# The last batch's shrinkage in 1024-column instructions over pairs of PSUM banks

## What was changed

Every engine gets a function `last_shrink` that replaces the shrinkage of the last batch; all other stages stay. A step still handles 1024 product columns, but now as one instruction per elementwise operation over two neighbouring PSUM banks. Products use banks 0 to 3 in two pairs, transposes banks 4 and 5 in turn. The transposes lag the products by two steps and the field addition by three. The elementwise buffers are views of tiles that are idle at that time (`pix`, `img`, `mid`, `x1`), and the coefficients go through four buffers where there were two.

```diff
--- before.py
+++ after.py
@@ -67,12 +67,12 @@
     return s, logs
 
 
-def quads(eng, count, lags, step):
-
-    for j in range(4):
+def quads(eng, count, lags, step, size=4):
+
+    for j in range(size):
         step(0, j, [lag <= j for lag in range(lags + 1)])
     with eng.Fori(1, count) as q:
-        for j in range(4):
+        for j in range(size):
             step(q, j, [True] * (lags + 1))
     for j in range(lags):
         step(count, j, [lag > j for lag in range(lags + 1)])
@@ -101,7 +101,7 @@
             step(14, j, [j - lag < 8 for lag in range(lags + 1)], None, [])
 
 
-def timeline(eng, B, forward_stage, inverse_stage):
+def timeline(eng, B, forward_stage, inverse_stage, last_shrink):
 
     inverse_stage(-2, inv=False, mix=True)
     forward_stage(-1, fwd=True, shrink=False, gram=True)
@@ -111,7 +111,7 @@
         inverse_stage(b, inv=True, mix=True)
     forward_stage(B - 2, fwd=True, shrink=True, gram=False)
     inverse_stage(B - 2, inv=True, mix=False)
-    forward_stage(B - 1, fwd=False, shrink=True, gram=False)
+    last_shrink(B - 1)
     inverse_stage(B - 1, inv=True, mix=False)
 
 
@@ -165,7 +165,12 @@
         ps = ctx.enter_context(nc.psum_tensor("ps", [128, 8, 512], F32))
 
 
-        crows = [split_a[:].rearrange("p a b n -> p (a b n)").bitcast(F32), rows[:]]
+        crows = [split_a[:].rearrange("p a b n -> p (a b n)").bitcast(F32), rows[:],
+                 split_b[:].rearrange("p a b n -> p (a b n)").bitcast(F32), mag[:].rearrange("p b n -> p (b n)")]
+        wide_held = pix[:].rearrange("p b j n -> p b (j n)")
+        wide_mag = img[:].rearrange("p (b d) a n -> p b (d a n)", b=2)
+        wide_pair = mid[:].rearrange("p b a n -> p b (a n)")
+        wide_sgn = x1[:].rearrange("p b a n -> p (b a n)").bitcast(BF16).rearrange("p (b n) -> p b n", b=2)
         xrows = [pix[:, 0].rearrange("p j n -> p (j n)"), pix[:, 1].rearrange("p j n -> p (j n)"),
                  mag[:].rearrange("p b n -> p (b n)"), held[:].rearrange("p b n -> p (b n)")]
         staged = x1[:].rearrange("p a b n -> p a (b n)")
@@ -204,7 +209,7 @@
         dve_init, pe_init, act_init = sem("dve_init"), sem("pe_init"), sem("act_init")
         pix_in = [sem("pix_in0"), sem("pix_in1")]
         xrows_in = [sem(f"xrows_in{i}") for i in range(4)]
-        crows_in = [sem("crows_in0"), sem("crows_in1")]
+        crows_in = [sem(f"crows_in{i}") for i in range(4)]
         img_in = [sem(f"img_in{i}") for i in range(4)]
         ftab_in = [sem(f"ftab_in{i}") for i in range(4)]
         itab_in = [sem(f"itab_in{i}") for i in range(4)]
@@ -226,6 +231,10 @@
                                     "mm8", "res"))
 
         block = ctx.enter_context(nc.Block())
+
+        def pair_of_banks(d):
+
+            return ps[:, 2 * d:2 * d + 2, :].rearrange("p b n -> p (b n)")
 
         def window(f, c):
 
@@ -391,7 +400,20 @@
                         load_coef(0, 0, 0)
                         load_coef(0, 1, 1)
 
-            timeline(sp, B, forward_stage, inverse_stage)
+            def last_shrink(b):
+                sp.wait_ge(i_mm8, 64 * b + CR)
+                sp.nop(nofuse=True)
+                for buf in (2, 3):
+                    load_coef(b, buf, buf)
+                for j in range(4):
+                    inv_tables(j, j)
+                with sp.Fori(0, CHUNKS // 4 - 1) as kk:
+                    for buf in range(4):
+                        sp.wait_ge(c_copy, 64 * b + 8 * kk + 2 * buf + 2 + CR)
+                        sp.nop(nofuse=True)
+                        load_coef(b, 4 * kk + buf + 4, buf)
+
+            timeline(sp, B, forward_stage, inverse_stage, last_shrink)
             for s in y_out:
                 sp.wait_ge(s, 16 * 32 * B + 16)
 
@@ -609,7 +631,43 @@
                         if j == 4:
                             att_turn(g)
                 inverse_rounds(pe, 3, inv, mix, step)
-            timeline(pe, B, forward_stage, inverse_stage)
+            def last_shrink(b):
+                pe.wait_ge(i_mlo, 64 * b + CR)
+                pe.wait_ge(i_img, 64 * b + CR)
+                pe.wait_ge(i_mid, 64 * b + CR)
+                pe.wait_ge(i_res, 64 * b + CR)
+
+                def products(q, j):
+                    src = crows[j // 2]
+                    if j % 2 == 0:
+                        pe.wait_ge(crows_in[j // 2], 16 * ((16 * b if j < 4 else 0) + q) + 16)
+                    pe.wait_ge(c_relu, 128 * b + 8 * q + j - 1 + CR)
+                    for a in range(2):
+                        o_ps = ps[:, 2 * (j % 2) + a, :].rearrange("p (i c h) -> p i c h", i=2, h=4)
+                        for t in range(2):
+                            at = 512 * t + N * a + H * (j % 2)
+                            mm = nc.tensor.matmul(o_ps[:, :, :, 2 * t:2 * t + 2], src[:, at:at + H], chan_w[:, :],
+                                                  start=True, stop=True)
+                    mm.then_inc(c_mm, 1)
+
+                def turns(q, j):
+                    src = crows[j // 2]
+                    pe.wait_ge(c_field, 64 * b + 8 * q + j - 1 + CR)
+                    for a in range(2):
+                        o_ps = ps[:, 4 + j % 2, N * a:N * a + N].rearrange("p (c h) -> p c h", h=4)
+                        for t in range(2):
+                            at = 512 * t + N * a + H * (j % 2)
+                            mm = nc.tensor.transpose(o_ps[:, :, 2 * t:2 * t + 2], src[:, at:at + H], eye[:, :])
+                    mm.then_inc(c_copy, 1)
+
+                def step(q, j, on):
+                    if on[0]:
+                        products(q, j)
+                    if on[2]:
+                        turns(q - 1 + (j + 6) // 8, (j - 2) % 8)
+                quads(pe, 8, 2, step, size=8)
+
+            timeline(pe, B, forward_stage, inverse_stage, last_shrink)
 
 
         @block.scalar
@@ -737,7 +795,22 @@
                     if mix and isinstance(h, int) and h == 0 and j == 2:
                         att_exp(g)
                 inverse_rounds(act, 3, inv, mix, step)
-            timeline(act, B, forward_stage, inverse_stage)
+            def last_shrink(b):
+                def step(q, j, on):
+                    u = 128 * b + 4 * q + j
+                    if on[1]:
+                        d = (j - 1) % 2
+                        act.wait_ge(c_less, u - 1 + 1 + CR)
+                        act.wait_ge(c_pair, u - 1 - 1 + CR)
+                        nc.scalar.activation(wide_mag[:, d], pair_of_banks(d), ACT.Relu).then_inc(c_relu, 1)
+                    if on[0]:
+                        act.wait_ge(c_scaled, u + 1 + CR)
+                        nc.scalar.activation(pair_of_banks(j % 2), wide_held[:, j % 2], ACT.Abs).then_inc(c_abs, 1)
+                        act.wait_ge(c_mult, u - 1 + CR)
+                        nc.scalar.activation(wide_sgn[:, j % 2], wide_held[:, j % 2], ACT.Sign).then_inc(c_sign, 1)
+                quads(act, 16, 1, step)
+
+            timeline(act, B, forward_stage, inverse_stage, last_shrink)
 
 
         @block.vector
@@ -923,7 +996,39 @@
                             att_place(g)
                 if inv:
                     inverse_rounds(dve, 3, inv, mix, step)
-            timeline(dve, B, forward_stage, inverse_stage)
+            def last_shrink(b):
+                def step(q, j, on):
+                    u = 128 * b + 4 * q + j
+                    grouped = "p (x c h) -> p x c h"
+
+                    def table(t):
+                        at = t[:, j % 2, bass.ds(2 * q + j // 2, 1), :].rearrange("p o (x h) -> p (o x) h", h=4)
+                        return at.unsqueeze(2).to_broadcast([128, 4, C, 4])
+
+                    if on[0]:
+                        dve.wait_ge(c_mm, u + 1 + CR)
+                        dve.wait_ge(c_sign, u - 1 + CR)
+                        nc.vector.tensor_tensor(wide_held[:, j % 2].rearrange(grouped, x=4, h=4),
+                                                pair_of_banks(j % 2).rearrange(grouped, x=4, h=4), table(v_t), ALU.mult)\
+                            .then_inc(c_scaled, 1)
+                    if on[3]:
+                        d = j - 3
+                        dve.wait_ge(c_pair, u - 3 + 1 + CR)
+                        dve.wait_ge(c_copy, 64 * b + 4 * q + j - 3 + 1 + CR)
+                        dst = field[:, d % 2].rearrange("p c (a h) -> p a c h", a=2)
+                        dst = dst[:, :, :, bass.ds(4 * (2 * q + d // 2), 4)]
+                        nc.vector.tensor_tensor(dst, wide_pair[:, d % 2].rearrange("p (a c h) -> p a c h", a=2, h=4),
+                                                ps[:, 4 + d % 2, :].rearrange("p (a c h) -> p a c h", a=2, h=4),
+                                                ALU.add).then_inc(c_field, 1)
+                    if on[0]:
+                        less = pair_of_banks(j % 2).rearrange(grouped, x=4, h=4)
+                        dve.wait_ge(c_abs, u + 1 + CR)
```

(22 more changed lines are left out.)

## What the kernel has to compute

```python
f1 = haar2d(x)
acc = jnp.zeros_like(f1[:, :conv_w.shape[1]])
for i in range(v.shape[0]):            # two branches
    f3 = f1 * v[i]                     # a factor per pixel
    f4 = jnp.einsum('bchw,oc->bohw', f3, conv_w[i])
    f5 = jnp.sign(f4) * jax.nn.relu(jnp.abs(f4) - tau[i])
    acc = acc + f5
y = haar2d(acc, inverse=True)
return y + x
```

## The kernel as it stood

| | |
|---|---|
| device time, median of 3 runs | 6847.0 us (6843.41 to 6847.4) |
| profiled execution, its own time | 6845.18 us |
| profiled execution, span | 6843.3 us |
| PE busy | 6388.8 us (93% of the span) |
| DVE busy | 4030.1 us (59%) |
| ACT busy | 3928.3 us (57%) |
| POOL busy | 2576.2 us (38%) |

### Its profile

The page is one execution under the profiler, slowest core; times in us unless marked ns, Lnnn a source line. Parts: engine busy times, 40 slices in busy tenths (PEclk is TensorE's granted clock), DMA queues, the critical chain, the costliest instruction groups (busy, mean ns, idle before and its releaser), DMA issues.

```text
span 6843.3 us, 143405 instructions
## 1 busy us (share of the span) xinstructions
PE 6388.8 (93%) x37984; PEld 5552.1 (81%) x37984; DVE 4030.1 (59%) x7293; ACT 3928.3 (57%) x7193; POOL 2576.2 (38%) x2564
## 2 busy tenths in 40 slices
PE   6797899999999999999999999999999999996689
PEld 4495699789988899888988899888997889895469
DVE  1142477557765577556765577655775578665556
ACT  1232566556665566556665566555665567655555
POOL 0000355225542355324542255323553256435642
PEclk9898999999999999999999999999999999997689
DMA  6676555665547555575556655575555655441124
GB/s 198 222 214 218 196 185 175 202 211 178 186 160 236 185 187 187 175 230 178 187 176 207 199 185 187 164 236 179 187 186 181 218 165 171 126 132 59 43 80 129
DMA packets 770828, 1217.26 MB, mean 178 GB/s; under 512 B 78854, under 2 KB 475047, under 8 KB 770568
## 3 DMA queue, kind: packets, MB, share of 16 engines
q1 hardware_dynamic: 623112, 945.68, 45.8%
q10 hardware_dynamic: 147456, 268.50, 10.4%
HBM read 808.13 MB, written 405.73 MB: 177 GB/s over the span
## 4 chain that ended last, share of the span: by engine, by line
PE 88%; DMA 4%; issue 2%; DVE 2%; ACT 1%; POOL 1%; SPq 1%; ACTq 0%; DVEq 0%; POOLq 0%
PE ps L435 26%; PE ps L502 13%; PE ps L437 13%; PE ps L453 7%; PE ps L461 7%; PE ps L445 7%; PE ps L413 6%; PE ps L579 5%; PE ps L513 3%; DMA mixed<-x 3%; POOL mag L940 1%; DMA pix<-in_x_pix 1%; ACT x L704 1%; DVE field L858 0%; DVE held L832 0%
## 5 line engine op out<-in xcount | busy, mean ns | idle before, releaser
L940 POOL TENSOR_TENSOR mag<-mag,sgn 128x512 f32<-128x512 f32 x1024 | 1189.1, 1161 | 2329.5 <-ACT mag L656 2303.1
L955 POOL TENSOR_TENSOR split_a<-field,split_a 128x512 fp32r<-128x512 f32 x512 | 652.1, 1274 | 1800.1 <-ACT split_a L716 1800.1
L435 PE MATMUL ps<-tab_a,img 128*128 128x256 f32 x4096 | 1237.0, 384 | 6.2 <-issue 5.4
L435 PE MATMUL ps<-tab_b,mid 128*128 128x256 f32 x4096 | 1223.7, 381 | 0.4 <-DVE x L867 0.4
L832 DVE TENSOR_TENSOR held<-ps,v_t 128x512 f32<-128x512 f32 x1024 | 708.5, 692 | 834.6 <-PE ps L502 790.4
L437 PEld LDWEIGHTS ps<-tab_a,img 128*128 128x128 f32 x4096 | 787.5, 192 | 110.3
L437 PEld LDWEIGHTS ps<-tab_b,mid 128*128 128x128 f32 x4096 | 778.6, 190 | 105.3
L437 PE MATMUL ps<-tab_a,img 128*128 128x128 f32 x4096 | 793.9, 276 | 0.0
L943 POOL TENSOR_TENSOR pair_sum<-mag 128x256 f32<-128x256 f32 x1024 | 744.8, 727 | 121.9 <-POOL mag L940 81.1
L437 PE MATMUL ps<-tab_b,mid 128*128 128x128 f32 x4096 | 787.2, 274 | 0.0
L435 PEld LDWEIGHTS ps<-tab_a,img 128*128 128x128 f32 x4096 | 707.6, 193 | 82.4 <-issue 6.6
(11 more groups left out here) (74 smaller groups left out, 10608.7 us busy)
## 6 DMA issues: line engine op xcount, KB each, us to landing
pix<-in_x_pix SPq DMA_DIRECT2D x256, 512.0 KB, 3.9
mixed<-x ACTq DMA_DIRECT2D x512, 256.0 KB, 3.1
img<-mixed SPq DMA_DIRECT2D x512, 256.0 KB, 2.6
tab_a<-filt SPq DMA_DIRECT2D x1024, 128.0 KB, 2.7
tab_b<-filt SPq DMA_DIRECT2D x1024, 128.0 KB, 2.7
coef<-res ACTq DMA_DIRECT2D x512, 256.0 KB, 2.0
out<-res SPq DMA_DIRECT2D x512, 256.0 KB, 3.2
pix<-in_x_rows SPq DMA_DIRECT2D x128, 512.0 KB, 4.8
```

What stands on the lines that cost most here:

```text
L435: nc.tensor.matmul(o_ps, src[:, 0, H * half:H * half + H], tab[:, N - 1::-1], start=True, stop=False)
L940: nc.gpsimd.tensor_tensor(mag[:, a], mag[:, a], sgn[:, a], ALU.mult).then_inc(c_mult, 1)
L955: nc.gpsimd.tensor_tensor(split_a[:, 1], src, split_a[:, 0].bitcast(F32), ALU.subtract)\
```

## Timing with the edit

New time over old: 0.9766, so faster.

The changed kernel took 6688.5 us (median of 4 runs, 6684.96 to 6688.93) against 6847.2 us before (median of 4 runs too): a ratio of 0.9766, 95% interval 0.9749 to 0.9783, 158.7 us faster. The prediction was 6731 us with a range of 6702 to 6775; the direction was right and the gain larger than the range allowed.

A forecast was written before the change was run, and what follows sets the result against it. It took a loop of waits between TensorE and VectorE to bound the last shrinkage: 64 x (6.09 - 4.2) = 121 us saved, about 5 us given back, so 6847 - 116, near 6731 us, range 6702 to 6775.

The forecast's parts named there:

- the clock term: In the last shrinkage, TensorE's clock below full was to make a step about 4.2 us instead of 3.7 us.
- That a loop of waits bound the stage, and no busy engine: Last shrinkage: waits between TensorE and VectorE, not a busy engine, set the old 6.09 us a step.
- The clock of the denser stage: TensorE in the changed last shrinkage was expected to be granted about 0.8 to 0.9, with a step of about 4.2 us.
- The pace at full clock: Last shrinkage: VectorE and ScalarE in turn 3.7 us a step, GpSimd at most 3.8, TensorE about 2.7.
- Fewer, wider instructions: Last shrinkage: half the elementwise instructions for the same elements, so fixed costs fall; no separate size given.
- Filling and draining: The deeper pipeline of the last shrinkage was to give back about 5 us of the saving.
- The range: Whole kernel: forecast time between 6702 and 6775 us, around 6731 us.

## Review

### Why the prediction missed: the clock term was too low

**The main cause.** The last shrinkage had been a closed loop: one PSUM bank held the transposes, so the field addition, the transposes, the products and the scaling of successive steps waited for one another, and a TensorE slowed to a mean granted clock of 0.67 made the loop longer still. The change opened it. The number that shows it: the changed kernel with its transposes put back into one bank took 6837.8 us, against 6688.5 as changed and 6847.2 before, so closing that bank's loop again loses 149 of the 159 us. It does so in two ways. With the single bank and added matmuls of zeros that held TensorE's clock at 1.00 the kernel took 6751.1 us: 62.6 us are the loop itself, 86.7 us the clock that falls with it (56 and 96 by the length of the stage alone). The clock alone, held up in the same way in the kernel before, gave 57 us there (6791.7 against 6848.6 us). The two are not separate gains: the slow clock came with the pauses that the loop made (0.63 with the single bank), and work put into these pauses brought it back. The change also gave the products a second pair of banks and let the field addition lag by three steps; what each of these is worth by itself was not measured.

**That a loop of waits bound the stage, and no busy engine: right.** VectorE's wait for the products, 163.8 us in 340, is 0.0 in 200 us after. The Trainium skill, "Perfetto Trace Analysis", section Matmuls, says that independent groups of matmuls should rotate through different PSUM banks, so that emptying one overlaps the next. The runs agree: with one bank fewer for the transposes the kernel took 149 us more.

**The clock of the denser stage: wrong, and this is the step that failed.** The prediction expected a granted clock of 0.8 to 0.9 and from it a step of 4.2 us. The clock was 1.00 in every stretch of 40 us from 6200 to 6400, and the step 3.53 us. 64 x (4.2 - 3.53) = 43 us, and 6731 - 43 is the measured 6688. Of these 43 us, 64 x (4.2 - 3.7) = 32 are the clock term, the step from the prediction's own pace at full clock, 3.7 us, to 4.2. The other 11 are that pace being a little high. The clock term had nothing behind it: by the prediction's own 2.7 us of TensorE work a step at full clock, a clock of 0.85 makes 3.2 us, still less than 3.7. Measured were about 2.4 us of TensorE work, 141 us in the 58 steps of 6195 to 6400 us. What the mean hid is that pace and clock moved together here: in the opened loop TensorE's pauses were 1.1 us and the clock was full, in the closed one they were 2.2 us and it was 0.67. The Trainium skill, "Perfetto Trace Analysis", section Matmul Optimizations, says that the engine scales its power with its utilization. No trace here shows power; what the rows show is the clock, 0.68 with 404 recorded matmuls in 205 us before and 1.00 with 696 after.

**The pace at full clock: right in form, a little high.** The prediction had 3.7 us for VectorE and ScalarE in turn and at most 3.8 us for GpSimd. Measured were 1.21 + 1.03 + 1.23 plus 0.06 us of hand-overs where 0.2 had been allowed, 3.54 us, and on GpSimd 2.14 + 1.27 us with a gap of 0.16 us less a small overlap, 3.53 us. Leaving out half of GpSimd's addition left the kernel at 6691.5 us, so the turn-taking is the bound. The products are close behind it: they ended 0.35 us before the next scaling began.

**Fewer, wider instructions: right in sign, small.** With every wide operation split in two and all else as changed the kernel took 6709.9 us: the width is worth 21 us, of which 18 are seen in the length of the stage itself.

**Four coefficient buffers: no term of the sum.** The prediction did not price them. With two buffers the changed kernel took 6785.5 us, 97 us more, since the products waited for a load every other step and the clock fell to 0.84. They are no gain of their own, as the old order at 6.09 us a step did not wait for its loads; they are what the transposes' lag of two steps needs.

**Filling and draining: right.** 5 us had been allowed, and 3.9 us more were measured from the first scaling to the first field addition. 64 steps at 2.55 us less are 163 us, and minus these 159, where 158.7 were measured.

**The range.** Its low end, 6702 us, stood for a step of 3.75 us. That is above the prediction's own pace at full clock, 3.7 us, which gives 6847 - 64 x 2.39 + 5 = 6699 us. So a full clock alone, with every other term as forecast, already fell outside.

### What to carry to other kernels

Where TensorE stands in a loop of waits and its granted clock lies between the levels, do not take a mean clock into the forecast. Work out the new pace at full clock and at a slow one, give each a chance, and let the range hold both. Room for TensorE at full clock is not enough to forecast full clock. With the single transposes bank and the clock held at 1.00 a step took 4.38 us, of which TensorE's own work is about 2.4, and yet without the added matmuls the clock was 0.63 and the step 5.89 us. Compare TensorE's pauses as well: 1.1 us a step at 1.00 in the changed kernel, 2.0 at 0.63 with the single bank, 2.2 at 0.67 in the kernel before. That is a comparison and no rule, since a pause of 3.8 to 4.1 us every other step went with 0.84.

Look for a single PSUM bank whose reader and writer lie in one loop, and count the lags: each stage of lag given to transposes needs input buffers to match. When parts of a change are undone one by one, their costs do not add up (149 + 97 + 21 us here for a gain of 159), since each undone part can hold the stage up by itself.

### What the runs showed of the hardware that was not expected

- **More work made the old kernel faster.** Four matmuls of zeros a step, 256 in all (recorded as 512), placed where TensorE waited, raised its clock from 0.68 to 0.98 and took 57 us off the kernel.
- **The busy share alone does not tell the clock.** From 6195 to 6400 us TensorE was busy for 131.46 us at 0.68 in the kernel before, and for 131.48 us at 1.00 in the changed kernel with every wide instruction split in two. Behind the same busy time stood 404 recorded matmuls in the one and 649 in the other, since each took longer at the slow clock.
- **The clock fell after some waits and not after others of the same length.** With two coefficient buffers TensorE stood idle for 3.92 us before 6299.92 and for 3.84 us before 6310.03. After the first the clock fell while the engine was at work again, after the second it did not (windows of 2 us):

```profile
6297.00:6299.00 2.00, 0.00 (x0) 0.00 (x0) 1.41 (x3) 1.90 (x3) 1.81 (x1) 1.00 0.80 233
6299.00:6301.00 2.00, 1.08 (x5) 0.98 (x6) 0.59 (x1) 1.23 (x2) 1.78 (x3) 1.00 0.07 29
6301.00:6303.00 2.00, 2.00 (x9) 1.65 (x8) 0.36 (x1) 0.00 (x0) 1.93 (x1) 0.57 0.00 0
...
6307.00:6309.00 2.00, 0.00 (x0) 0.00 (x0) 1.41 (x3) 1.90 (x3) 1.58 (x1) 1.00 0.77 211
6309.00:6311.00 2.00, 0.97 (x5) 0.87 (x6) 0.82 (x1) 1.47 (x2) 1.84 (x3) 1.00 0.13 51
6311.00:6313.00 2.00, 2.00 (x13) 1.77 (x12) 0.82 (x1) 0.00 (x0) 2.00 (x1) 1.00 0.00 0
```

  Of the 30 such waits from 6198 to 6493 us, 3.77 to 4.14 us long, the one before 6310.03 is the only one after which the first eight recorded matmuls took 1.99 us; after the others they took 2.47 to 3.67. What decides between the two stays open.
- **An instruction over a pair of PSUM banks cost no penalty.** VectorE took 1.21 to 1.23 us for 1024 columns and 0.69 for 512, ScalarE 1.03 and 0.60. GpSimd, which here works on SBUF alone, took 2.14 and 1.16. Each saves about 0.17 us per doubled instruction.
